# Moving one query tile's mask addition in banded attention from TensorE to VectorE

**Profiler page.** The page is one execution under the profiler, slowest core; times in us unless marked ns, Lnnn a source line. Parts: engine busy times, 40 slices in busy tenths (PEclk is TensorE's granted clock), DMA queues, the critical chain, the costliest instruction groups (busy, mean ns, idle before and its releaser), DMA issues.

```text
span 3070.3 us, 52347 instructions; the slowest of 8 cores (3053.4 to 3070.3 us)
## 1 busy us (share of the span) xinstructions
PE 2764.5 (90%) x14752; PEld 1219.7 (40%) x14752; DVE 1770.5 (58%) x3648; ACT 2027.5 (66%) x2564; POOL 745.8 (24%) x1039
## 2 busy tenths in 40 slices
PE   4879898889898988887999998999999997699999
PEld 2433343334333433333444443444444443244444
DVE  4756676666666666654545454666666655353543
ACT  2579999999999999994454453455555553345445
POOL 2311111111111111212313121233333323263431
PEclk9999999999999999998999999999999997799999
DMA  8300000000000000531432250111111103213221
GB/s 200 110 23 6 10 6 10 6 10 6 8 6 10 6 10 6 89 104 45 84 116 102 106 148 25 37 34 32 41 32 34 32 13 78 74 47 114 107 103 76
DMA packets 73423, 161.77 MB, mean 53 GB/s; under 512 B 8640, under 2 KB 42304, under 8 KB 73024
## 3 DMA queue, kind: packets, MB, share of 16 engines
q1 hardware_dynamic: 67392, 138.50, 13.5%
q0 software_dynamic: 5760, 19.93, 4.1%
HBM read 126.02 MB, written 50.33 MB: 57 GB/s over the span
## 4 chain that ended last, share of the span: by engine, by line
PE 73%; ACT 11%; DVE 7%; issue 5%; DMA 2%; POOL 1%; ACTq 0%; SPq 0%; DVEq 0%; POOLq 0%
PE psum L684 11%; PE psum L721 10%; ACT pt L990 9%; PE psum L740 8%; PE psum L775 7%; PE psum L765 7%; PE psum L852 4%; PE psum L833 3%; PE psum L842 2%; PE psum L917 2%; PE psum L878 2%; PE psum L874 2%; PE psum L583 2%; PE psum L754 2%; PE psum L787 2%
## 5 line engine op out<-in xcount | busy, mean ns | idle before, releaser
L990 ACT ACTIVATE pt<-psum 128x1024 bf16<-128x1024 f32 (+3 forms) x1152 | 1041.4, 949 | 74.5 <-PE psum L684 62.4
L684 PE MATMUL psum<-QB,KB 128*128 128x512 bf16 (+3 forms) x2304 | 649.0, 363 | 88.3 <-ACT pt L990 77.3
L721 PE MATMUL psum<-pt,VB 128*128 128x512 bf16 (+3 forms) x2304 | 647.5, 363 | 63.1 <-DVE accs L1224 45.9
L1209 DVE TENSOR_SCALAR pt<-pt 128x1024 bf16<-128x1024 bf16 x896 | 421.6, 482 | 356.4 <-ACT pt L990 354.2
L1026 ACT ACTIVATE hid<-psum,b_s 128x512 bf16<-128x512 f32 x512 | 349.4, 688 | 352.2 <-PE psum L765 347.2
L1449 POOL TENSOR_TENSOR atn<-accs,lnd 64x512 bf16<-64x512 f32 x128 | 165.6, 1293 | 1071.8 <-ACT lnd L1003 1048.0
L1334 DVE TENSOR_REDUCE mx<-psum 128x1 f32<-128x384 f32 (+2 forms) x512 | 254.9, 539 | 230.3 <-PE psum L878 211.8
L684 PEld LDWEIGHTS psum<-QB,KB 128*128 128x128 bf16 x2304 | 183.4, 97 | 424.5 <-issue 348.8
L721 PEld LDWEIGHTS psum<-pt,VB 128*128 128x128 bf16 x2304 | 216.7, 98 | 311.2 <-issue 111.9
L1107 ACT ACTIVATE pc<-psum 128x1024 bf16<-128x1024 f32 (+2 forms) x192 | 190.2, 991 | 213.7 <-PE psum L900 213.7
L765 PE MATMUL psum<-pl,W_v 128*128 128x512 bf16 x1024 | 305.7, 381 | 4.9 <-DVE atc L1349 3.9
(11 more groups left out here) (120 smaller groups left out, 3554.9 us busy)
## 6 DMA issues: line engine op xcount, KB each, us to landing
xa<-x SPq DMA_DIRECT2D x32, 512.0 KB, 5.6
att<-aD SPq DMA_DIRECT2D x16, 1024.0 KB, 8.0
xr<-x SPq DMA_DIRECT2D x32, 512.0 KB, 8.6
x2D<-xr SPq DMA_DIRECT2D x32, 512.0 KB, 2.6
xc<-x2D SPq DMA_DIRECT2D x32, 512.0 KB, 3.8
xr<-x2D SPq DMA_DIRECT2D x32, 512.0 KB, 7.8
out<-xr SPq DMA_DIRECT2D x32, 512.0 KB, 2.7
aD<-atn SPq DMA_DIRECT2D x64, 128.0 KB, 1.9
```

The source lines that it names most:

```text
L684: ins = e.matmul(bank((g % 2) * 2 + h, o, 512), KB[s][h][:, u * 128:u * 128 + 128], QB[s][h][:, c * 512 + o:c * 512 + 512], start=True, st ...
L721: ins = e.matmul(bank(4 + h, o, 512), VB[p // 2 % 2][:, vo + h * 64:vo + h * 64 + 128], pt[(g - LAG) % 6][:, h * 512 + o:h * 512 + 512], s ...
L990: e.activation(out=pt[g % 6][:].rearrange("p (h j) -> p h j", h=2)[:, :, o:512], in_=psum[:, (g % 2) * 1024:(g % 2) * 1024 + 1024] .rearra ...
L1209: e.tensor_scalar(out=pg, in0=pg, scalar1=P_HI, scalar2=P_LO, op0=ALU.min, op1=ALU.max).then_inc(sem["pt_rdy"], 1)
```

**Timings so far.**

| | before |
|---|---|
| median of three runs | 3084.7 us |
| the profiled execution | 3071.88 us |
| its span, slowest of 8 cores | 3070.3 us (3053.4 to 3070.3) |
| TensorE busy | 2764.5 us, 90% |
| VectorE busy | 1770.5 us, 58% |
| ScalarE busy | 2027.5 us, 66% |
| GpSimd busy | 745.8 us, 24% |
| chain that ended last | PE 73%, ACT 11%, DVE 7%, issue 5% |
| 2300 to 2400 us (banded stage) | PE busy 96.86, DVE 65.13, ACT 55.17, POOL 31.69 us; granted clock 1.00 |

**Task.**

```python
q = (x @ q_w.T + q_b).reshape(B, S, 16, 64).transpose(0, 2, 1, 3)   # k, v alike
scores = jnp.einsum('bhqd,bhkd->bhqk', q, k) / scale
masked = (col > row) | (row - col >= 256)
scores = jnp.where(masked[None, None], -jnp.inf, scores)
attn = jax.nn.softmax(scores, axis=-1)
out = jnp.einsum('bhqk,bhkd->bhqd', attn, v)
return out.transpose(0, 2, 1, 3).reshape(B, S, D) @ o_w.T + o_b
```

**Modification.** For tile 1 of each unit, TensorE leaves the mask matmul out. VectorE waits for the scores of both heads, adds the mask in place in the two banks (the first and last block of 128 columns, or only the last in the first chunk), and each reduction waits for its head's addition. The other three tiles are as before.

```diff
@@ tensor_program, maxima(n, t) @@
                 for j, (col, o, ln) in enumerate(runs):
                     for h in range(2):
                         hs = slice(h * 64, h * 64 + 64)
-                        e.matmul(bank(4 + h, o, o + ln), qw_[c % 2][hs, p * 512 + t * 128:p * 512 + t * 128 + 128],
-                                 KR[p // 6][hs, col:col + ln], start=(j == 0), stop=False)
+                        last = t == 1 and j == len(runs) - 1
+                        ins = e.matmul(bank(4 + h, o, o + ln),
+                                       qw_[c % 2][hs, p * 512 + t * 128:p * 512 + t * 128 + 128],
+                                       KR[p // 6][hs, col:col + ln], start=(j == 0), stop=last)
+                        if last:
+                            ins.then_inc(sem["s1_ps"], 1)
+                if t == 1:
+
+                    return
                 for h in range(2):
                     if w == 384:
                         ins = e.matmul(bank(4 + h).rearrange("p (b j) -> p b j", j=128)[:, 0:3:2, :], ident[:],
@@ vector_program, maxima(n, t) @@
                 w = (q + 1 - max(0, q - 2)) * 128
+                if t == 1:
+
+                    e.wait_ge(sem["s1_ps"], n * 8 + t * 2 + 2)
+                    if w == 384:
+                        for h in range(2):
+                            a = bank(4 + h, 0, 384).rearrange("p (b j) -> p b j", j=128)[:, 0:3:2, :]
+                            e.tensor_tensor(out=a, in0=a, in1=swab[:].rearrange("p (b j) -> p b j", j=128),
+                                            op=ALU.add).then_inc(sem["s1_cut"], 1)
+                    else:
+                        for h in range(2):
+                            a = bank(4 + h, w - 128, w)
+                            e.tensor_tensor(out=a, in0=a, in1=swab[:, 128:256], op=ALU.add).then_inc(sem["s1_cut"], 1)
                 for h in range(2):
+                    if t == 1:
+                        e.wait_ge(sem["s1_cut"], n * 2 + h + 1)
                     e.wait_ge(sem["s1_ps"], n * 8 + t * 2 + h + 1)
                     e.tensor_reduce(out=mx[n % 3][:, h * 4 + t:h * 4 + t + 1], in_=bank(4 + h, 0, w),
                                     axis=AX.X, op=ALU.max).then_inc(sem["mx_sb"], 1)
```

More of the change, by code:

```diff
@@ L367, in build @@
         sems("bias_ld", "vb_ld", "xc_ld0", "xc_ld1", "vone_set", "kw_ps", "vw_ps", "qw_ps", "kw_sb", "vw_sb", "qw_sb",
-             "s1_ps", "mx_sb", "mxn_sb", "mT_ps", "mT_sb", "m_ld0", "m_ld1",
+             "s1_ps", "s1_cut", "mx_sb", "mxn_sb", "mT_ps", "mT_sb", "m_ld0", "m_ld1",
              "wsc_ps", "wex_sb", "wmsk", "wpv_ps", "wln_sb", "wrec_sb", "watn_sb", "watn_st0", "watn_st1")
```

**Predicted.** The prediction took TensorE's own order of work, plus its waits, to bound the banded stage. From 3078 us, 0.4 us average over 62 units added 25 us, giving 3103 us, likely between 3078 and 3132 us.

**Effect.** New time over old: 1.0099, so slower.

The changed kernel is slower by one per cent: the ratio to the kernel before is 1.0099, with a 95% interval of 1.0064 to 1.0134, about 30 us. Its median is 3117.74 us (3100.68 to 3179.77, 4 runs). The kernel before now has a median of 3139.1 us over 4 runs (3072.13 to 3414.07); the plain medians of both hold runs in which half of the chip ran with a lower clock, and the ratio leaves those out.

What follows compares the result with a forecast made beforehand.

Steps and rivals of the forecast that it cites:

- this chain: Banded stage, each unit: tile 1's scores, maxima of tile 1, division, then the values matmuls, for which TensorE waits.
- 0.4 us for each of 62 units, 25 us: Banded stage: 0.4 us average growth over 62 units that divide behind a tile 1 lengthens the stage by 25 us.
- a granted clock that stays at 1.00: Banded stage: TensorE's granted clock read as 1.00 from 2300 to 2400 us; no time added for clock falls.
- a base of 3078 us: Whole kernel before the change: starting time of 3078 us, from fast executions lying between 3072 and 3085 us.
- The additions cost 0.8 us a pair: VectorE, tile 1: two additions over 256 columns take 0.8 us, judged by a 256-column reduction of 0.42 us.
- A unit gets longer by 0.4 us on average: Banded units: 0.27 us longer in the unit read, 0.55 us where division follows its reductions at once; 0.4 us average.
- A gap of 0.27 us ahead of the division: VectorE, one unit read: division began 0.27 us after the reductions, and that gap absorbs half of the delay.
- TensorE's own matmuls set a unit's time: Banded stage: TensorE busy 96.86 of 100 us; removing the 0.22 us mask pair saves 14 us if nothing else moved.
- 62 units pay: Banded stage: 62 units divide behind a tile 1 and so carry the average 0.4 us growth.
- 3103 us: Whole changed kernel: forecast time of 3103 us, from 3078 us plus 25 us, likely between 3078 and 3132 us.
- The strongest way to the other side: Rival: slack and VectorE idle time hide the additions, 14 us of mask matmuls come off, 3064 us; no separate chance given.

**Why the prediction had the mechanism right and its sum wrong.**

The banded attention runs in 64 units of work. In each, TensorE scores the query tiles, VectorE takes their maxima, and between the maxima of tile 1 and tile 2 VectorE divides the output of the unit before; TensorE's next matmuls with the values wait for that division. The main cause of the measured slowdown (ratio 1.0099, about 30 us) is that the two VectorE additions of a unit, 0.76 us, stand in this one part of the unit where TensorE waits for VectorE. The missing mask matmuls let VectorE start sooner and give back 0.30 us. So the division starts and ends 0.47 us later, and TensorE starts the values 3.62 us behind tile 1's scores in place of 3.15 us. With the very same additions on tile 3, where VectorE idles ahead of them and TensorE's waits for VectorE stay near what they were, the kernel took 0.9954 of the time before (0.9937 to 0.9972). With neither additions nor mask on tile 1 it took 0.9989 (0.9977 to 1.0002). These two kernels show the cause.

The forecast had this chain, but for the reciprocal of which more below. The step that failed is the sum that it made of it: 0.4 us for each of 62 units, 25 us, at a granted clock that stays at 1.00, on a base of 3078 us. The longer chain is shown in 48 units and makes 20.8 us there; the falls of TensorE's clock, to which the forecast gave no term, add 3.2 to 6.8 us in the same units, 6.8 us on the slowest core; and the kernel before took 3083 us at the least in the 14 runs beside the experiments. Too many units and no clock lean opposite ways, so it is partly luck that 25 us came near the measured 30 us (20 to 41 us by the interval, which holds the 25 us too).

- **The additions cost 0.8 us a pair, estimated from a reduction of 256 columns.** Right: one takes 427 ns in the profile, the pair 0.76 us from first start to last end, the second starting 0.34 us behind the first. The Trainium skill, in "Vector Engine (DVE) Microarchitecture Reference", section "5.2 Measured stream behaviour on trn2", gives 1.0417 ns per column and about 75 ns per instruction once they overlap; as an estimate that is 342 ns for 256 columns. The trace agrees with its 0.34 us between the two starts.
- **A unit gets longer by 0.4 us on average.** Right: 0.43 us over the 48 units between the ninth and the 57th negation of the maxima (VectorE negates once a unit), and 33 of them grew by 0.44 to 0.49 us (11.38 to 11.85 us, or 11.86 to 12.33 us). The forecast had 0.55 us for such a unit, and made its 0.4 us by mixing it with units that grow by 0.27 us.
- **A gap of 0.27 us ahead of the division absorbs half of the cost in some units.** The forecast read it in one unit and left open what it was. In nearly all units before the division starts 0.10 to 0.11 us behind the end of the reciprocal that ScalarE makes for it, and in most of them that is just as the reductions end; in a few the reciprocal comes later than the reductions, by up to 0.3 us. The unit that the forecast read is another case: there the reciprocal had ended 0.45 us before the division started, and no wait in the profile accounts for the gap. That stays open; this unit grew by 0.12 us (11.73 to 11.85 us), where the forecast had 0.27 us. The reciprocal is what the forecast left out, and it matters for the next point.
- **TensorE's own matmuls set a unit's time, and the mask pair holds it 0.22 us a unit, 14 us if nothing else moves.** On tile 1 everything else does move: with the pair and the additions both gone a unit is only 0.02 us shorter, because TensorE then waits for the division, and the division for ScalarE's reciprocal, at the same place of the unit as before. On tile 3 the pair is worth 0.20 us a unit in the mean. The forecast used the pair only to start its chain sooner, so its total did not suffer; its rival of 14 us could not have come true on tile 1 even with additions that cost nothing.
- **62 units pay.** Not shown: the 48 units do, 583.4 - 562.6 = 20.8 us, counting each unit on the core where it was shortest. The units ahead of them, whose tile 1 in the first chunk adds to one block of 128 columns only, added 0.1 us. Behind them the first unit grew by 0.47 us as well, but the clock falls there before the change too, and nothing can be read of the rest.
- **The clock was taken as 1.00 throughout.** This term was missing. The 48 units took 586.6 to 590.2 us on the eight cores, where 583.4 us is the sum with no fall in it. Before, no core's clock fell between 1970 and 2540 us; after, each core's fell three to five times. With the 2.5 us between the slowest cores behind the 57th negation, 20.8 + 6.8 + 2.5 gives 30.1 us, and 0.0099 of 3085 us gives 30.5 us. The closeness is chance: the eight cores of the kernel before differ by 10 us in that last part.
- **3103 us, from a base of 3078 us, between 3078 and 3132 us.** The measured 3117.74 us lies in the range, 15 us above the 3103 us. About 5 us of that are the rise, forecast as 25 us and measured as about 30 us, and most of the rest is the base, the middle of two times (3072 and 3085 us).
- **The strongest way to the other side, 14 us faster with the additions in idle time.** It did not happen on tile 1, and it is what happened on tile 3: 0.0046 of 3085 us is 14 us.

What is shown and what is not: that the place of the additions is the cause is shown by moving them. That the clock fell because TensorE idled more is only seen side by side: the kernel before and the one with the additions on tile 3 have no fall on any core, the one without additions or mask has one on three cores, the changed one three to five on each. The kernel with mask pair and additions, in which TensorE idles most, has eight on one core and three on each of the others, so more idle time did not simply mean more falls. No run held the waits fixed and changed the clock.

**What to carry to other kernels.**

A lower busy share says how much work an engine can take, not where. Before work moves to the "idle" engine, follow what stands behind it in that engine's own order: here 0.76 us of additions were free behind the scores of query tile 3 and, with the mask matmuls off TensorE, cost 0.43 us a unit behind tile 1, because the division for TensorE's next matmuls came next. What comes off the busy engine was worth its length here where that engine waited for nothing soon after (0.20 us a unit on tile 3); in front of a wait it turned into idle time (0.02 us on tile 1).

**What the runs showed of the hardware.**

Behind idle times of 1 us and less the granted clock fell, and that cost time once more. One core of the changed kernel (core 4), TensorE near a chunk's end (timeline):

```profile
2250.07 0.32 PE L924 MATMUL psum<-pc,vst 128*128 128x384 bf16 x1 [0.41 <-DVE atc L1370]
...
2252.32 0.34 PE L875 MATMUL psum<-KR,qc 64*128 64x384 bf16 x2 [1.01 <-DVE mx L1355]
2252.59 0.39 PE L885 MATMUL psum<-swab_s,ident 128*128 128x256 bf16 x2
2252.82 3.31 PE L852 MATMUL psum<-W_vw,xnT 128*128 128x512 bf16 x8
```

and its stretches around that point (granted clock third from the right):

```profile
2244.00:2253.00 9.00, 7.58 (x54) 3.39 (x53) 6.62 (x15) 4.47 (x7) 3.16 (x8) 1.00 0.20 59
2253.00:2262.00 9.00, 9.00 (x47) 3.63 (x46) 5.36 (x13) 2.29 (x4) 1.50 (x6) 0.81 0.05 16
2253.30:2256.00 2.70, 2.70 (x8) 0.98 (x7) 0.70 (x2) 0.00 (x0) 0.08 (x1) 0.50 0.07 23
```

TensorE had been busy 7.58 of 9 us, with idles of 0.41 and 1.01 us at the end; then eight matmuls took 3.31 us that took 1.90 us from 2246.72 us on. The 0.81 is a mean of the two levels, 2.4 and 1.2 GHz, over the stretch: from 2253.3 to 2256 us the clock is 0.50. In the changed kernel a unit in which the clock fell took 1.4 to 1.9 us longer than the same unit on a core where it did not. At the same point of the kernel before, on the same core, TensorE idled too, 0.89 us, and the clock held: it was 1.00 in the 9 us around that idle, with TensorE busy 8.00 us, and in the 9 us behind. The Trainium skill, in "TensorE: Matmul & The Clock Gate", section "What's actually happening", calls the clock binary and lets it follow how busy TensorE has been. That the trace agrees is seen from the 0.50 above and from the 1.00 on either side of it; how much idle is enough no run here tells.
